# Row maxima 22 steps ahead of the scores, their transposes in the ring, and a new table of events, in a two-layer cross-attention kernel

## The chip, the cores and the metric

The kernel runs on one core of a Trainium2 chip. The metric is the time of one execution on the device in microseconds. The kernel before took 1521.48 us (median of three runs, 1520.74 to 1533.31); the execution that was profiled took 1526.53 us.

## The reference, cut to what matters

Sixteen items, each with `x` and `ctx` of 256 channels by 512 positions, go through two attention layers. The mask is all ones in this data, but the kernel handles any.

```python
# layer 1: 16 heads of 16 channels, scores 512 x 512 for each head
q, k, v = Wq @ x + bq, Wk @ ctx + bk, Wv @ ctx + bv      # all 256 x 512, then cut into heads
attn = softmax(where(mask, q.T @ k * 0.25, -inf), axis=keys)
mean, ex2 = attn @ v, attn @ (v * v)
x1 = (instance_norm(x, mask) * sqrt(relu(ex2 - mean**2)) + mean) * mask
# layer 2: one head of 32 channels over x1 and the same ctx
q2, k2, v2 = W1q @ x1 + b1q, W1k @ ctx + b1k, W1v @ ctx + b1v
out = softmax(q2.T @ k2) @ v2 + x1
```

## The kernel before, in words

**The pipeline.** Every engine has its own program in order, and semaphores join them. The program runs over iterations `b`; one iteration holds 22 blocks `m`, and in it the engines work on several items at once: layer 1's scores of item `b`, the row maxima of item `b + 1`, the projections of items further ahead, layer 2 of the items before. The table `AT` (line 33) says at which block an event of item `d` stands: event `when` falls into block `when % 22` of iteration `d + when // 22`. `STACK_LOADS` (line 51) does so for the loads of the score operands, and `UNITS` (line 29) says how many steps of the attention sum stand in each block.

**A block on TensorE.** It issues three jobs into the *ring* (three slots of PSUM, line 184), then the block's steps of the attention sum into `att` (line 520), then at most one *filler* into the single tile `spare` (line 445): a projection of q, k, v, k2, q2 or v2, one of layer 2's four score matmuls `s2`, or a quarter of its output `o2`. A ring job is a score step `st` (line 491), freed by ScalarE's exp (line 565); a step of row maxima `mx` (line 507), freed by VectorE's reduction (line 852); or a transpose `t2` of layer 2's probabilities (line 441). A tile is claimed when the job three before it in the ring, or the one before it in `spare`, has been freed.

**The scores.** They are exact to fp32 by splitting q and k into two parts; the parts go to DRAM (lines 298) and come back as stacked rows in `q_stack` and `k_stack` (line 277), a *half* of eight heads' pairs at a time. Scores are computed transposed, keys on partitions, so each query's maximum must be subtracted as an extra row of the operand. Hence `mx` runs ahead of `st`: the maxima of 16 steps, one half of an item, are transposed (`shift`, line 456), negated and split by VectorE (lines 807 and 809), stored to DRAM and loaded back as two rows of `q_stack` (lines 285 and 292). Steps 0 and 16 of `st` wait for them. Before the change, `mx` of item `b + 1` runs beside `st` of item `b`, 32 steps ahead.

**From layer 1 to layer 2.** Each four attention steps end a pair of heads: ScalarE copies `att` (line 651), SyncE stores it (line 312). After the eighth, the denominators are gathered (line 322), inverted (line 863), stored (line 337) and loaded back spread over partitions (line 345). VectorE multiplies `mean` (line 872) and `ex2` with them; `x1`, q2, the four `s2`, the transposes `t2` and the output `o2` follow, and VectorE adds each half of it to `x1` (line 940).

**Queues.** SyncE issues the DMAs of the score path and of the moments; ScalarE issues the loads of `x`, `ctx` and the mask, the mask rows of `k_stack` (line 578) and the store of the result.

Of the kernel before, what the change touches and what calls it, by code (L numbers as in the profile page):

```python
# [15 lines left out]
STRIP = 64  # L16
ROW_MASK = D * len(Q_PARTS)
# [15 lines left out]
AT = {  # L33
# [3 lines left out]

    "load q": -51, "load k": -58, "load maskrow 0": -32, "load maskrow 1": -21, "load v": -9, "load x": 22,
    "load ctx 1": 17, "mask": 24, "x sums 0": 26, "x sums 1": 27, "mean^2": 32, "sqrt": 34, "scale 0": 47,
    "result": 55,  # L40

    "v^2": -4, "mask x 0": 25, "mask x 1": 25,

    "invert": 26, "stats": 29, "mean": 30, "ex2": 31, "var": 33, "x scale": 36, "x shift": 37, "x mask": 38,
    "scale 1": 47,

    "store k": -39, "store q": -46, "shift 0": -7, "shift 1": 4, "gather dens": 24, "gather mean": 25,
    "gather ex2": 26, "spread inv": 27,
}

STACK_LOADS = {0: {-33: 2, -32: 1, -31: 1, -30: 2, -29: 1, -28: 1, -27: 2, -26: 1, -25: 1},
               1: {-21: 2, -20: 1, -19: 2, -18: 1, -17: 2, -16: 1, -15: 2, -14: 1}}
assert all(sum(_by.values()) == 4 * len(Q_PARTS) for _by in STACK_LOADS.values())
BIG = {AT["t2", _n] % BLOCKS: ("t2", -(AT["t2", _n] // BLOCKS), _n) for _n in range(2)}
FILLERS = {_when % BLOCKS: (*_job[:1], -(_when // BLOCKS), _job[1]) for _job, _when in AT.items()
           if isinstance(_job, tuple) and _job[0] != "t2"}
# [13 lines left out]
assert len(JOBS) % RING == 0 and len(SPARE_JOBS) == 18  # L70
# [5 lines left out]
FIRST, LAST = -3, B + 1  # L76
# [26 lines left out]
SEQUENCE, SPARE_SEQUENCE = in_order(JOBS), in_order(SPARE_JOBS)  # L103
# [9 lines left out]
def build(nc, x_in, ctx_in, mask_in, wqT, bq, wkT, bk, wvT, bv, w1qT, b1q, w1kT, b1k, w1vT, b1v, out):  # L113
# [13 lines left out]
    with ctx:  # L127
# [23 lines left out]
        w1q_sb, w1k_sb = sb("w1q_sb", [P, CH, P], fp32), sb("w1k_sb", [P, CH, P], fp32)  # L151
        bq_sb, bk_sb = sb("bq_sb", [P, CH], fp32), sb("bk_sb", [P, CH], fp32)
        b1q_sb, b1k_sb = sb("b1q_sb", [P, 1], fp32), sb("b1k_sb", [P, 1], fp32)
# [22 lines left out]
        q2, k2 = sb("q2", [P, T], fp32r), sb("k2", [P, T], fp32r)  # L176
# [11 lines left out]
        ONES = 1 + 2 * len(k_stack)  # L188
        CONSTS = 2 + 2 * len(q_stack) + len(values)
# [55 lines left out]
        def _(sp):  # L245
            for dst, src, into in ((wq_sb, wqT, wq_in), (wk_sb, wkT, wk_in)):
                sp.dma_start(dst[:, :, :], src.rearrange("(c p) o -> p c o", p=P)).then_inc(into, 16)
            for dst, src, into in ((bq_sb, bq, wq_in), (bk_sb, bk, wk_in)):
                sp.dma_start(dst[:, :], src).then_inc(into, 16)
            sp.dma_start(mask_u8[:, :], mask_in).then_inc(mask_u8_in, 16)  # L250
            sp.wait_ge(wk_in, 32)
# [4 lines left out]
            sp.wait_ge(consts, CONSTS)  # L256
            sp.wait_ge(ones_made, ONES)
# [3 lines left out]
            sp.wait_ge(maskrow_out, 16)  # L261

            def load_stack(d, p, half, first, count):
                if first == 0:
                    sp.wait_ge(*made["st"].after(d - 2, 16 * half + 16))
# [83 lines left out]
            def body(b, p):  # L349
                for m in range(BLOCKS):  # L350
# [24 lines left out]
                    if d is not None:  # L375
                        spread_inverses(d)
# [599 lines left out]
```

## Time and profile before

| | |
|---|---|
| median of three runs | 1521.48 us |
| profiled execution | 1526.53 us, its span 1524.4 us |
| TensorE (matmul) busy | 1377.0 us, 90% |
| VectorE busy, ScalarE busy | 919.1 us and 919.9 us, 60% each |
| mean granted clock | 0.939 of full speed |
| DMA | 121 GB/s over the span |
| first score step | at 95.29 us |

In the timeline rows below, the columns are: start in us, duration in us, engine, line, operation, output and inputs, shapes, how many instructions were merged, and in brackets how long the engine was idle ahead of it and what ended that. Queue entries (`SPq`) are DMA issues: their time is that of issuing, not of the transfer. Matmuls overlap, so their place is read from start to start.

### The profile page before, as it was taken

To read this page: it belongs to the slowest core of one execution; us is meant where nothing else is said; L and a number is where in the kernel's file an instruction comes from. 1 tells how busy PE (TensorE), PEld (TensorE's weight loads), DVE (VectorE), ACT (ScalarE), POOL (GpSimd) and SP (SyncE) were. 2 spreads that over 40 slices of the span, in tenths; PEclk is the share of its full clock that TensorE was granted. 3 is DMA by queue.
4 is the path that set the end of the run, shared out by engine and by line. 5 is a ranking of instruction groups with operands and counts; after the bars stand their busy time and mean duration, and the time that the engine had idled before them with its cause. 6 is when DMAs were issued, how large, how long until landed. Compare 5 with 4: busy or idle time off the path is not lost.

```text
span 1524.4 us, 16850 instructions
## 1 busy us (share of the span) xinstructions
PE 1377.0 (90%) x5600; PEld 521.6 (34%) x5600; DVE 919.1 (60%) x1078; ACT 919.9 (60%) x1297; POOL 166.4 (11%) x124
## 2 busy tenths in 40 slices
PE   4699979999989999999999999999998999898865
PEld 1233233333334333333434333343433333332232
DVE  3566666676666666666667657666765666663232
ACT  1046656666666756666675756667675666567642
POOL 5010101010101101010110201010010100000000
PEclk7589989999999999999999999999999999899986
DMA  5836554455354444546446444535535443412120
GB/s 153 183 89 157 131 139 116 140 131 153 98 159 117 120 132 123 148 116 152 114 121 161 118 130 127 145 95 155 137 112 138 126 135 87 98 58 75 42 80 14
DMA packets 111445, 183.88 MB, mean 121 GB/s; under 512 B 19040, under 2 KB 24688, under 8 KB 111232
## 3 DMA queue, kind: packets, MB, share of 16 engines
q1 hardware_dynamic: 82432, 130.90, 33.8%
q10 hardware_dynamic: 28928, 51.91, 11.5%
q8 instruction: 45, 0.74, 0.2%
q14 instruction: 40, 0.33, 0.1%
HBM read 121.91 MB, written 60.85 MB: 120 GB/s over the span
## 4 chain that ended last, share of the span: by engine, by line
PE 70%; DMA 11%; DVE 4%; SPq 3%; issue 3%; ACT 2%; ACTq 0%; DVEq 0%
PE att L520 26%; PE spare L416 10%; PE ring L491 8%; PE ring L507 8%; PE spare L424 7%; PE spare L430 7%; DMA shift<-neg_max 5%; DMA inv_den<-inv_dram 4%; PE spare L467 2%; DMA inv_dram<-dens 2%; DVE row_max L852 2%; SPq L329 2%; PE ring L441 1%; DVE x L940 1%; SPq L277 1%
## 5 line engine op out<-in xcount | busy, mean ns | idle before, releaser
L852 DVE TENSOR_REDUCE row_max<-ring 128x2 f32<-128x1024 f32 x512 | 609.4, 1220 | 289.7 <-PE ring L507 284.6
L565 ACT ACTIVATE probs<-ring 128x1024 f32<-128x1024 f32 x512 | 507.2, 1024 | 190.0 <-PE ring L491 186.1
L520 PE MATMUL att<-probs,values 128*33 128x512 f32 x2048 | 522.6, 616 | 5.8 <-ACT raw L651 4.6
L491 PE MATMUL ring<-q_stack,k_stack 51*128 51x512 f32 x1024 | 226.9, 442 | 32.0 <-DVE row_max L852 31.4
L507 PE MATMUL ring<-k_stack,q_stack 49*128 49x512 f32 x1024 | 230.7, 451 | 14.2 <-DVE row_max L852 6.7
L520 PEld LDWEIGHTS att<-probs,values 128*33 128x33 f32 x2048 | 90.8, 111 | 231.5 <-issue 221.5
L430 PE MATMUL spare<-probs2T,values 128*128 128x512 f32 x256 | 138.2, 668 | 29.2 <-DVE x L940 26.3
L491 PEld LDWEIGHTS ring<-q_stack,k_stack 51*128 51x128 f32 x1024 | 97.6, 189 | 147.3 <-DVE row_max L852 77.9
L507 PEld LDWEIGHTS ring<-k_stack,q_stack 49*128 49x128 f32 x1024 | 98.7, 190 | 130.7 <-issue 69.3
L758 POOL TENSOR_TENSOR split_k<-split_k 128x512 fp32r<-128x512 f32 x32 | 40.8, 1274 | 609.9 <-ACT split_k L660 609.8
L651 ACT ACTIVATE raw<-att 128x512 f32<-128x512 f32 x128 | 77.2, 603 | 30.6 <-PE att L520 30.4
L416 PE MATMUL spare<-ctx_k,wk_sb 128*128 128x512 f32 x128 | 77.9, 739 | 15.2 <-DMA bq_sb<-bq_dram 7.6
L430 PEld LDWEIGHTS spare<-probs2T,values 128*128 128x128 f32 x256 | 47.4, 204 | 117.6 <-issue 76.9
L416 PE MATMUL spare<-xs,wq_sb 128*128 128x512 f32 x128 | 69.0, 665 | 13.1 <-DMA xs<-x_dram 7.1
L935 DVE TENSOR_REDUCE stats<-spare 128x1 f32<-128x512 f32 x64 | 44.3, 692 | 59.2 <-PE spare L467 59.2
L622 ACT ACTIVATE probs<-spare,stats 128x512 f32<-128x512 f32 x64 | 44.0, 688 | 56.8 <-DVE stats L935 55.7
L658 ACT ACTIVATE split_q<-spare,bq_sb 128x512 fp32r<-128x512 f32 x32 | 22.0, 688 | 88.9 <-PE spare L416 88.9
L776 POOL TENSOR_TENSOR xs<-xs,mask_b 128x512 f32<-128x512 f32 x32 | 40.0, 1270 | 294.5 <-ACT mask_b L692 294.5
L758 POOL TENSOR_TENSOR split_q<-split_q 128x512 fp32r<-128x512 f32 x32 | 40.8, 1274 | 285.5 <-ACT split_q L660 285.5
L424 PE MATMUL spare<-w1v_sb,ctx_v 128*128 128x256 f32 x256 | 63.8, 392 | 1.5 <-DVE x L940 0.8
L424 PE MATMUL spare<-wv_sb,ctx_v 128*128 128x256 f32 x256 | 64.8, 397 | 0.3 <-ACT values L636 0.3
L872 DVE TENSOR_TENSOR mean<-mean,inv_den 128x512 f32<-128x512 f32 x32 | 20.7, 688 | 64.7 <-DMA inv_den<-inv_dram 64.7
(69 smaller groups left out, 1009.7 us busy)
## 6 DMA issues: line engine op xcount, KB each, us to landing
q_stack<-parts_q SPq DMA_DIRECT2D x192, 128.0 KB, 3.8
k_stack<-parts_k SPq DMA_DIRECT2D x192, 128.0 KB, 4.0
moments_dram<-raw SPq DMA_DIRECT2D x256, 66.0 KB
xs<-x_dram ACTq DMA_DIRECT2D x32, 512.0 KB, 3.6
parts_q<-split_q SPq DMA_DIRECT2D x32, 512.0 KB, 3.4
parts_k<-split_k SPq DMA_DIRECT2D x32, 512.0 KB, 6.6
ctx_v<-ctx_dram ACTq DMA_DIRECT2D x32, 512.0 KB, 3.8
ctx_k<-ctx_dram ACTq DMA_DIRECT2D x16, 512.0 KB, 8.4
```

The lines of the kernel that those rows point to most:

```text
L416: last = nc.tensor.matmul(dst, w[:, c, cols], data[:, c, :], start=(c == 0), stop=(c == CH - 1))
L424: last = nc.tensor.matmul(dst[:, j * C:j * C + C], data[:, c, kb * P:kb * P + P], w[:, c, :], start=(c == 0), stop=(c == CH - 1))
L430: last = nc.tensor.matmul(spare[:, :], values2[:, mb, n * P:n * P + P], probs2T[:, mb, :], start=(mb == 0), stop=(mb == KB - 1))
L491: last = nc.tensor.matmul(ps[:, a, :], k_stack[p][rows, h, kb * P:kb * P + P], q_stack[p][rows, h, :], start=True, stop=True)
L507: last = nc.tensor.matmul(ps[:, a, :], q_stack[o][rows, h, qb * P:qb * P + P], k_stack[o][rows, h, :], start=True, stop=True)
L520: last = nc.tensor.matmul(att[STRIP * a:STRIP * a + COLS, :], values[p][:, kb, HALF * a + h, :], probs[h % 2][:, kb, a, :], start=(kb == 0 ...
L565: nc.scalar.activation(probs[h % 2][:, kb, :, :], slot("st", b, t), ACT.Exp, scale=SCALE).then_inc(exp_done.sem, 1)
L622: nc.scalar.activation(probs2[:, n, :], spare[:, :], ACT.Exp, bias=stats2[:, 0, n:n + 1], accum_out=stats2[:, 1, n:n + 1]).then_inc(exp2_d ...
L651: nc.scalar.activation(raw[j % 2][:, :], att[:, :], ACT.Copy).then_inc(att_copied.sem, 1)
L758: nc.gpsimd.tensor_tensor(out=splits[n][:, half, 1, :], in0=splits[n][:, half, 1, :].bitcast(fp32), in1=splits[n][:, half, 0, :].bitcast(f ...
L852: nc.vector.reduce_max(row_max[:, t // 16, :, t % 16], slot("mx", d, t), axis=AX.X).then_inc(max_done.sem, 2)
L935: nc.vector.reduce_max(stats2[:, 0, n:n + 1], spare[:, :], axis=AX.X, negate=True).then_inc(max2_done.sem, 1)
```

## The change

All of it is order and place; only k2 and q2 lose work.

- `mx` runs 22 steps ahead of `st`, not 32: beside score step `t` stands the step of maxima `t + 21` of the same item, or `t - 11` of the next.
- The transposes `shift` go into the ring, after the block's filler, instead of `spare`.
- The first item's k and q (`START`) are projected through the ring before the loop, which starts an iteration later (`FIRST` is -2); their bias activations and splits stand there too. Of the q stack only the first buffer's rows of ones are set ahead of them.
- k parts are loaded ahead of q parts, and the mask rows are issued by SyncE between the two, no longer by ScalarE.
- Store and load of the shift rows, and of the inverses, are events of their own, so SyncE no longer stands still between the two.
- q2 and k2 have three groups of 32 rows instead of four; k2 needs one correction by VectorE instead of two.
- `AT`, `UNITS` and `STACK_LOADS` have new numbers; ScalarE copies a pair's moments ahead of its loads of the block.

```diff
-UNITS = (2, 2, 1, 1, 1, 1, 2, 1, 1, 1, 1, 2, 1, 1, 2, 2, 1, 1, 2, 2, 2, 2)
+UNITS = (2, 1, 2, 1, 2, 1, 1, 2, 1, 0, 1, 1, 1, 2, 1, 3, 0, 3, 1, 2, 2, 2)
...
+LEAD = 21
...
-    "ex2": 26, "spread inv": 27,
...
+    "store inv": 26, "load inv": 29,
...
-SCORES = [_job for _t in range(STEPS) for _job in (("st", 0, _t), ("mx", 1, _t))]
+SCORES = [_job for _t in range(STEPS)
+          for _job in (("st", 0, _t), ("mx", (_t + LEAD) // STEPS, (_t + LEAD) % STEPS))]
...
-    BLOCK_JOBS.append(_jobs + SCORES[_next:_next + _count])
+    BLOCK_JOBS.append(_jobs + SCORES[_next:_next + _count] + ([SHIFTS[_m]] if _m in SHIFTS else []))
...
-FIRST, LAST = -3, B + 1
+FIRST, LAST = -2, B + 1
...
+START = [("k", 0, 0), ("k", 0, 1), ("q", 0, 0), ("q", 0, 1)]
+SEQUENCE = START + in_order(JOBS)
...
+                if first == 6:
+                    sp.wait_ge(*maskrow_in[half].after(d, 0))
+                    for row in (ROW_MASK, STRIP + ROW_MASK):
+                        sp.dma_start(k_stack[p][row:row + 1, here, :].bitcast(fp32),
...
-                    n, a, j = load // 6, load // 3 % 2, load % 3
+                    n, a, j = 1 - load // 6, load // 3 % 2, load % 3
+                    if load == 6:
+                        sp.wait_ge(*parts_out[0].after(d, 32))
...
-            def load_shift(d, p, half):
+            def store_shift(d, p, half):
...
+            def load_shift(d, p, half):
                 sp.wait_ge(*shift_out[half].after(d, 16))
...
+            def shift(b, kind, off, n):
+                d = b + off
+                ps = claim(b, kind, off, n)
+                pe.wait_ge(*max_done.after(d, 32 * n + 32))
+                nc.tensor.transpose(ps[0:32, 0, 0:P], row_max[:, n, :, :].rearrange("p a r -> p (a r)"),
+                                    ident[:, :]).then_inc(made[kind].sem, 1)
...
+            act.wait_ge(wk_in, 32)
+            for half in range(2):
+                part_1(1, "k", 0, half, bk_sb, slot("k", 0, half)[:, 0, :])
...
-                for lo in (32, 96):
-                    last = nc.vector.scalar_tensor_tensor(
...
+                nc.vector.scalar_tensor_tensor(out=k2[32:64, :], in0=spare[32:64, :], scalar=b1k_sb[32:64, :],
```

What the order becomes is seen at three places. The first is TensorE's start of the program (`ring<-k_stack,q_stack` is `mx`, `ring<-q_stack,k_stack` is `st`, `wv_sb` marks the projection of v). Before:

```order
L416 MATMUL spare<-ctx_k,wk_sb 128x512 x2
L416 MATMUL spare<-xs,wq_sb 128x512 x4
L416 MATMUL spare<-ctx_k,wk_sb 128x512 x4
L416 MATMUL spare<-xs,wq_sb 128x512 x4
L507 MATMUL ring<-k_stack,q_stack 128x512 x14
L416 MATMUL spare<-ctx_k,wk_sb 128x512 x2
L507 MATMUL ring<-k_stack,q_stack 128x512 x26
```

Now:

```order
L452 MATMUL ring<-ctx_k,wk_sb 128x512 x4
L452 MATMUL ring<-xs,wq_sb 128x512 x4
L452 MATMUL spare<-ctx_k,wk_sb 128x512 x2
L553 MATMUL ring<-k_stack,q_stack 128x512 x20
L452 MATMUL spare<-ctx_k,wk_sb 128x512 x2
L553 MATMUL ring<-k_stack,q_stack 128x512 x4
```

The first maxima come after five projections of 128 columns of weights, not seven (two matmuls each), and of the second item only one stands ahead of them.

The second is SyncE's queue in one iteration, from the gathers of the moments to the shift rows of the second half. Before:

```order
L329 DMA mean<-moments_dram 128x1x512 x2
L277 DMA q_stack<-parts_q 16x4x512
L329 DMA ex<-moments_dram 128x1x512 x2
L285 DMA shift<-neg_max 32x2x128
L292 DMA q_stack<-shift 2x2048 x2
L277 DMA k_stack<-parts_k 16x4x512 x2
L337 DMA inv_dram<-dens 128x64
L345 DMA inv_den<-inv_dram 128x1x512 x2
```

Now:

```order
L364 DMA inv_dram<-dens 128x64
L356 DMA mean<-moments_dram 128x1x512 x2
L302 DMA k_stack<-parts_k 16x4x512 x2
L339 DMA moments_dram<-raw 33x512 x2
L302 DMA k_stack<-parts_k 16x4x512 x2
L375 DMA inv_den<-inv_dram 128x1x512 x2
L302 DMA k_stack<-parts_k 16x4x512
L310 DMA shift<-neg_max 32x2x128
L293 DMA k_stack<-maskrow 1x4x512 x2
L302 DMA q_stack<-parts_q 16x4x512
L319 DMA q_stack<-shift 2x2048 x2
```

The inverses now go out and come back ahead of the shift rows, and other transfers stand between a store and its load.

The third is TensorE around the transpose of the second half's maxima (`ident,row_max`; `w1k_sb` is k2, `probs2T` is `o2`). Before:

```order
L416 MATMUL spare<-ctx_v,w1k_sb 128x512 x2
L507 MATMUL ring<-k_stack,q_stack 128x512 x2
L491 MATMUL ring<-q_stack,k_stack 128x512 x2
L507 MATMUL ring<-k_stack,q_stack 128x512 x2
L520 MATMUL att<-probs,values 33x512 x2
L456 MATMUL spare<-ident,row_max 32x128
```

Now:

```order
L479 MATMUL spare<-probs2T,values 128x512 x2
L539 MATMUL ring<-q_stack,k_stack 128x512 x2
L553 MATMUL ring<-k_stack,q_stack 128x512 x2
L539 MATMUL ring<-q_stack,k_stack 128x512 x2
L566 MATMUL att<-probs,values 33x512 x2
L498 MATMUL ring<-ident,row_max 32x128
```

The transpose followed k2 by one block in the same tile; now it stands in block 8, between the two halves of `o2`, in a tile of the ring, and score step 16 is the eighth score job after it, where it was the 21st.

## Rows read from the trace of the kernel before

**Rows 1.** The page: span and instructions.

```profile
span 1524.4 us, 16850 instructions
```

**Rows 2.** Windows: length, busy time of PE, PEld, DVE, ACT, POOL; clock, DMA.

```profile
346.73:431.53 84.80, 82.92 (x351) 31.73 (x351) 56.72 (x68) 57.14 (x82) 9.46 (x8) 0.98 0.50 135
...
867.33:958.02 90.69, 85.61 (x350) 32.26 (x350) 56.80 (x68) 57.14 (x82) 9.45 (x8) 0.94 0.47 126
...
704.00:780.00 76.00, 75.35 (x327) 28.59 (x323) 50.50 (x58) 50.72 (x71) 8.26 (x7) 1.00 0.52 136
```

**Rows 3.** Timeline of PE at the second half's transpose, three iterations.

```profile
174.03 0.28 PE L456 MATMUL spare<-ident,row_max 128*32 128x128 f32 x1 [0.45 <-DVE k L842]
...
695.42 0.29 PE L456 MATMUL spare<-ident,row_max 128*32 128x128 f32 x1 [0.48 <-DVE k L842]
696.68 0.50 PE L491 MATMUL ring<-q_stack,k_stack 51*128 51x512 f32 x2 [0.97 <-DVE row_max L852]
...
697.81 0.50 PE L491 MATMUL ring<-q_stack,k_stack 51*128 51x512 f32 x2 [0.39 <-DVE row_max L852]
698.24 1.92 PE L520 MATMUL att<-probs,values 128*33 128x512 f32 x4
700.09 2.72 PE L416 MATMUL spare<-ctx_k,wk_sb 128*128 128x512 f32 x4
...
1391.62 0.28 PE L456 MATMUL spare<-ident,row_max 128*32 128x128 f32 x1 [1.17 <-DVE k L842]
```

**Rows 4.** Timeline of DVE and of PE at the second part of o2.

```profile
891.39 1.29 DVE L872 TENSOR_TENSOR mean<-mean,inv_den 128x512 f32<-128x512 f32 x2 [5.18 <-DMA inv_den<-inv_dram]
...
893.40 3.78 PE L430 MATMUL spare<-probs2T,values 128*128 128x512 f32 x4 [3.50 <-DVE x L940]
```

**Rows 5.** Timeline of SyncE's queue: shift rows of both halves, load of inverses.

```profile
871.60 0.38 SPq L285 DMA_DIRECT2D shift<-neg_max  x1
...
878.50 0.54 SPq L292 DMA_DIRECT2D q_stack<-shift  x2
...
883.13 1.22 SPq L345 DMA_DIRECT2D inv_den<-inv_dram  x2
...
921.84 0.32 SPq L285 DMA_DIRECT2D shift<-neg_max  x1
...
923.41 0.52 SPq L292 DMA_DIRECT2D q_stack<-shift  x2
```

**Rows 6.** Timeline of PE: one block without a wait, and the next.

```profile
733.25 0.51 PE L507 MATMUL ring<-k_stack,q_stack 49*128 49x512 f32 x2
...
735.14 1.98 PE L416 MATMUL spare<-ctx_k,wk_sb 128*128 128x512 f32 x4
737.06 0.50 PE L491 MATMUL ring<-q_stack,k_stack 51*128 51x512 f32 x2
```

**Rows 7.** Timelines of PE, SyncE's queue and DVE: from the start to the first score step.

```profile
7.64 3.75 PE L416 MATMUL spare<-ctx_k,wk_sb 128*128 128x512 f32 x4 [7.64 <-DMA bq_sb<-bq_dram]
...
24.94 3.29 SPq L298 DMA_DIRECT2D parts_k<-split_k  x2
...
32.10 2.68 SPq L277 DMA_DIRECT2D q_stack<-parts_q  x6
...
50.83 8.02 DVE L852 TENSOR_REDUCE row_max<-ring 128x2 f32<-128x1024 f32 x7 [31.19 <-PE ring L507]
...
95.29 0.50 PE L491 MATMUL ring<-q_stack,k_stack 51*128 51x512 f32 x2 [0.63 <-DVE row_max L852]
```

**Rows 8.** Timelines of ACT and PE: layer 2's scaling and its first transpose.

```profile
869.91 1.33 ACT L686 ACTIVATE probs<-probs,stats 128x512 f32<-128x512 f32 x2 [2.41 <-DVE stats L917]
...
874.12 1.04 PE L441 MATMUL ring<-ident,probs 128*128 128x128 f32 x8
```

**Rows 9.** Timeline of DVE behind the last item's scores.

```profile
1460.56 1.52 DVE L842 SCALAR_TENSOR_TENSOR k<-spare,b1k_sb,k 32x512 fp32r<-32x512 f32 x2 [5.10 <-ACT k L729]
...
1463.12 0.55 DVE L863 RECIPROCAL dens<-dens 128x64 f32<-128x64 f32 x1
```

More of the change, by code:

```diff
@@ L16 @@
 STRIP = 64
+P1 = 3 * D1
 ROW_MASK = D * len(Q_PARTS)
@@ L53 @@
+    "x mask": 39, "scale 1": 46, "store k": -30, "store q": -22, "store shift 0": -4, "store shift 1": 8,
+    "load shift 0": -2, "load shift 1": 10, "gather dens": 22, "gather mean": 26, "gather ex2": 24,
+    "store inv": 26, "load inv": 29,
+}
+STACK_LOADS = {0: {-28: 1, -26: 1, -24: 2, -21: 2, -20: 3, -19: 3},
+               1: {-19: 1, -18: 1, -17: 1, -16: 2, -15: 1, -13: 1, -12: 2, -10: 1, -9: 1, -7: 1}}
 assert all(sum(_by.values()) == 4 * len(Q_PARTS) for _by in STACK_LOADS.values())
@@ L54 @@
 BIG = {AT["t2", _n] % BLOCKS: ("t2", -(AT["t2", _n] // BLOCKS), _n) for _n in range(2)}
+SHIFTS = {AT["shift", _n] % BLOCKS: ("shift", -(AT["shift", _n] // BLOCKS), _n) for _n in range(2)}
 FILLERS = {_when % BLOCKS: (*_job[:1], -(_when // BLOCKS), _job[1]) for _job, _when in AT.items()
-           if isinstance(_job, tuple) and _job[0] != "t2"}
+           if isinstance(_job, tuple) and _job[0] not in ("t2", "shift")}
 O2_REST = {(_m + 1) % BLOCKS: (_off, _n) for _m, (_kind, _off, _n) in FILLERS.items() if _kind == "o2"}
@@ L75, with behind @@
 assert len(PAIR_END) == HALF
-FIRST, LAST = -3, B + 1
+FIRST, LAST = -2, B + 1
+def behind(event, other):
+    return -((AT[other] - AT[event]) // BLOCKS) - 1
 def exists(d):
@@ L373, in body @@
                         gather(d, parity(p, when), ex2, 1, ex2_in)
-                    d = due(b, m, AT["spread inv"])
-                    if d is not None:
-                        spread_inverses(d)
-                    for half in range(2):
-                        when = AT[f"shift {half}"]
-                        d = due(b, m, when)
-                        if d is not None:
-                            load_shift(d, parity(p, when), half)
                     when = AT["store q"]
@@ L389, in body @@
                         store_parts(1, d, parity(p, when))
+                    for half in range(2):
+                        loaded = 0
+                        for when, count in STACK_LOADS[half].items():
+                            d = due(b, m, when)
+                            if d is not None:
+                                load_stack(d, parity(p, when), half, loaded, count)
+                            loaded += count
             iterations(sp, body)
@@ L545, in body @@
                         kind, off, n = FILLERS[m]
-                        if exists(b + off):
+                        if exists(b + off) and (kind, b + off, n) not in START:
                             filler(b, kind, off, n)
@@ L551, in body @@
                             out2(b + off, n, (2, 3)).then_inc(made["o2"].sem, 1)
+                    if m in SHIFTS and exists(b + SHIFTS[m][1]):
+                        shift(b, *SHIFTS[m])
+            for kind, _, n in START:
+                start(kind, n)
             iterations(pe, body)
@@ L600, in loads @@
                 if d is not None and not (d == 0):
-                    act.wait_ge(*x_scaled.after(d - 4, 2))
+                    act.wait_ge(*made["q"].after(d - 1, 2))
+                    act.wait_ge(*x_scaled.after(d + behind("load q", "load x"), 2))
                     act.dma_start(xs[:, :, :], rows(x_in, d)).then_inc(xq_in.sem, 16)
@@ L604, in loads @@
                 if d is not None:
-                    if exists(d + 1):
-                        act.wait_ge(*made["v"].after(d + 1, 2))
+                    before = d + behind("load ctx 1", "load v")
+                    if exists(before):
+                        act.wait_ge(*made["v"].after(before, 2))
                     act.dma_start(ctx_v[:, :, :], rows(ctx_in, d)).then_inc(ctx1_in.sem, 16)
@@ L783, in body @@
                             part_rest(1, b + off, half)
-            pool.wait_ge(consts, CONSTS)
+            pool.wait_ge(consts, VALUES_READY)
+            for n in (1, 0):
+                for half in range(2):
+                    part_rest(n, 0, half)
             iterations(pool, body)
@@ L801, in shift_rows @@
             def shift_rows(d, half):
-                ps = spare[0:32, 0:P]
+                ps = slot("shift", d, half)[0:32, 0, 0:P]
                 dve.wait_ge(*made["shift"].after(d, half + 1))
```

226 lines of the change are left out of this document (116 added, 110 removed), and 6 rows, old and new, of the table AT.

## The prediction

> **What bounds the kernel now.** I read the page's totals first, then windows of one iteration each, then the timeline at each place where TensorE waits, and last the queue that feeds it. The span is 1524.4 us [rows 1]; with the 2.1 us around it the profiled execution took 1526.5, which is 0.33% above the median of 1521.48. I sum against the span, add 2.1 and take off 0.33%.
>
> TensorE is the bound in the middle: from 704 to 780 us it is busy for 75.35 of 76 us at full clock [rows 2]. A block there has no hole: 733.25 to 737.06, that is 3.81 us, of which the filler alone is 1.92 [rows 6]. VectorE and ScalarE are busy for about 57 us of an iteration [rows 2], so they cost only where they are late at a place. Between the same event of iterations 1 and 15 (174.03 and 1391.62) lie 14 iterations of 86.97 us on average [rows 3], yet the best of those shown takes 84.80 and a bad one 90.69 [rows 2]. The time divides at these marks into A, 95.29 to the first score step [rows 7]; B, 78.7 to 174.03; C, 1217.6; D, 132.8 to the end of the span.
>
> What one iteration would take without a wait: even the best one contains the waits around the second half's transpose, 0.48 + 0.97 + 0.39 = 1.84 us, and after them four attention matmuls that take 1.92 where 1.05 is usual, and a projection of 2.72 where 1.98 is usual [rows 3, 6]: the granted clock is down to its lower level there and costs 1.6 more. So 84.8 - 1.8 - 1.6 = 81.3 us (81.4 by these figures). Some iterations are lighter: the first of the 14 has no output of layer 2 behind it (about 10.6 us, by five and a half fillers of 1.92), the last two have three and four projections fewer (5.8 and 7.7). That makes 14 x 81.3 - 24 = 1114 us of work in C; **103.6 us, 7.4 per iteration, are waits and what the clock does after them.** The largest is in rows 4: VectorE stands 5.18 us for the inverses before it can multiply `mean`, the addition of the first half of `o2` is queued behind that, and TensorE waits 3.50 us for the tile and then runs at half clock (3.78 for what takes 1.98). The inverses are late because SyncE is: it stores the shift rows at 871.60, can load them only at 878.50, and comes to the inverses after that, at 883.13; they reach VectorE at 891.39 [rows 4, 5].
>
> **The change, part by part.**
>
> *The start (A).* Before, maxima start at 50.83 after VectorE has waited 31.19 us, and run at 8.02 / 7 = 1.15 us each [rows 7]. Now the k parts come first. Two projections at half clock end at 7.64 + 2 x 3.75 = 15.1 [rows 7]; with the activations and the split I take 18 for the store (estimate; 24.94 before). From store to first load were 32.10 - 24.94 = 7.2 us, so loads start at about 25; twelve at 2.68 / 6 = 0.45 are 5.4, the mask rows about 1, and some 3.5 until the last has landed: maxima start at 35. Bounds: 31 with the clock up, 42 if the q parts, which are projected behind k, are late by another 7.2. Sixteen maxima are 18.4 us; the 32 of before took 44.5 instead of 36.8, so I add half of those 7.7 for the projections in between, and get 57. Then transpose, negation, store (1.57 to 6.9 us from issue to load [rows 5]) and landing: some 8. First score step at 66, between 60 and 76, instead of 95.29: **-29**.
>
> *Work that moves out of the start.* Eleven maxima now run beside the last item's scores instead of alone, at most 11 x 0.51 = 5.6 us, at least nothing; I take 3.3, since matmuls of one block overlap by a third. Three projections that stood in the start now stand in C: 3 x 1.92 = +5.8.
>
> *Transposes in the ring, k2 in three parts.* The transpose no longer follows k2 in `spare` by one block: there VectorE's two corrections (1.52 [rows 9]) had to end first. This takes away the 1.84 and, I think, the 1.6 behind it. What is late next: the transpose waits for a slot of the ring, freed by the exp of a step issued a whole block earlier, and VectorE's negation of 0.6 us holds the maxima behind it. Between nothing and 0.6 per half; the rows nearest are the 0.39 and 0.97 of rows 3, so I take 0.3 a half, 0.6 an iteration. In return the shift rows have less time. After the transpose of the second half come block 9 (no attention step, a filler: 2.8 us), block 10 (3.8) and one score job, 6.9 us. Alone, the store takes 1.57 us to the load [rows 5]; 0.7 for VectorE, 0.5 to issue and some 2.5 to land make 5.3. So it fits by 1.6 us. The first half has four us more.
>
> *The mask rows* move from ScalarE's queue to SyncE's, four issues an iteration of at most 0.5 us; SyncE waits mostly on ScalarE's copies, so they are hidden, and with that cover gone they would delay a load by 2 us that has ten to spare.
>
> *Inverses.* They are inverted in block 3, stored in 4, loaded in 7, needed in 9. From the load's issue to use were 891.39 - 883.13 = 8.3 us [rows 4, 5] with other large transfers around; blocks 7 and 8 and the maxima of 9 give 4.7 + 2.2 + 2.5 = 9.4, and `mean` now stands behind the addition of the first half of `o2` on VectorE. So the 3.50 of rows 4 goes, with the 1.8 behind it. If inverses are late by 2 us, the ring's three tiles still cover part of it.
>
> *What the new table makes late.* Layer 2's scaling of the probabilities stands one block later for ScalarE relative to the transposes: it ended at 871.24, and the transpose began at 874.12 [rows 8], a spare of 2.9 us. Now `t2` stands in block 4, not 5, one block of 3.8 less. So a wait of 0.9 is left, 0.4 more at the second, since ScalarE copies late. With 0.6 from above, and half of a clock fall of 1.6 as in rows 3, the loss is 0.9 + 0.4 + 0.6 + 0.8 = 2.7; I take **3 us per iteration in place of 7.4**. Bounds: 1 (nothing but the ring) and 7.4 (as before).
>
> *The end (D).* The inversion of the last item stood behind k2's corrections, 1460.56 to 1463.12 [rows 9]; now it is ahead of k2: -2.6. One transposition less behind k2: -3 (1.17 of waiting in rows 3, the rest its clock). With the 3.3 of maxima: 132.8 - 2.3 = 130.5.
>
> *The sum.* A 66, B 78.7 - 0.7 (fewer waits at its start) = 78, C 1114 + 5.8 + 14 x 3 = 1161.8, D 130.5: 1436.3. With 2.1 and less 0.33%: **1434 us.**
>
> **The rivals.**
>
> *One wait takes the other's place.* TensorE is in order and the ring has three tiles; a schedule this full may lose as much at new places, above all where block 4 wants `t2` and block 9 has no attention step. For it: 7.4 us are lost now although no engine is over 70% busy. Against it: the two largest losses have one cause each, and both are moved. C is then 1223, the time 1495.
>
> *The start stays bound by transfers.* The loads of half a stack, not the projections, may set it: in rows 7 18 us pass between the first load and the first maxima. But what stood between were the second item's projections in TensorE's order. With the first score step at 80: 1448.
>
> *The shift rows are late: slower.* When the queue is loaded, the store takes 878.50 - 871.60 = 6.9 us to the load, not 1.57 [rows 5]. In the new order the load of the inverses stands one block ahead of the store on that queue. With 6.9 and a landing of 4 us the rows come 6.9 + 0.7 + 0.5 + 4 = 12.1 after the transpose and score step 16 waits 5.2, then runs at half clock for 2 to 3 more, in 15 iterations: about 8 x 15 = 120 on top of the forecast, 1554. It decides from 6.9 us on; to make the kernel no faster the round trip must take about 11. Against it: the inverses are issued some 7 us ahead of the store, and need 8.3 by the worst row. The Trainium skill (DMA: Bandwidth & Descriptors, Queues, rings and completion order) says that on each DMA engine descriptors of one queue are consumed in ring order; by that rule a shift store waits for all that SyncE issued before it, mask rows included, while ScalarE's queue takes turns with it. Rows 5 agree: 6.9 behind the gathers, 1.57 without. By the rule this rival decides wherever SyncE issues in bursts, and the forecast holds where the queue has run empty.
>
> *Better still.* Losses of 1 us: 1406.
>
> **How the numbers follow.** Forecast (losses of 2 to 5, start of 60 to 72) 0.57; the waits stay 0.17; the start gains half 0.10; better 0.10; late shift rows 0.06. The likeliest gives 1434, by itself 1415 to 1468. The range leaves out the slow case, the best half of the better one and the upper part of the staying waits: 1404 to 1496. Run to run this kernel can tell about 1%, 15 us, from no change: faster than 1506 is 0.89, within it 0.05, slower 0.06.
>
> **What will show it.** First score step near 66 in the timeline; maxima from 35. The mark of the second half's transpose without a wait for k2, and followed by matmuls at full clock. No wait of the second part of `o2` for the addition; VectorE's wait for the inverses under 1 us. Iterations of 84 to 85 us. TensorE's largest new wait at `t2` for ScalarE's scaling, about 1 us. Step 16 waiting for the shift rows more than 1 us an iteration, or iterations over 87, would prove the forecast wrong.

## The result, and the profile after

The changed kernel takes 1476.2 us (median of four, 1468.9 to 1488.0) against 1527.4 for the kernel before beside it: a ratio of **0.968, interval 0.962 to 0.974**. The forecast was 1434, the range 1404 to 1496. The profiled execution took 1468.88 us, with a span of 1467.1: 57.3 less than [rows 1], 30.8 more than the 1436.3 of the forecast's sum. By the forecast's marks (the first score step, and the second half's transpose of iterations 1 and 15, now at 162.35 and 1360.07), 31.7 of the 57.3 us come from the start, 19.9 from the 14 iterations (86.97 to 85.55 us each) and 5.7 from the stretches ahead of them and behind.

The waits of TensorE, changed kernel (us in all, how often, the longest):

```profile
PE ring L539 <- DMA q_stack<-shift: 38.6, 15, 4.3
PE ring L553 <- DMA q_stack<-parts_q: 11.3, 1, 11.3
...
PE ring L490 <- ACT probs L732: 6.8, 13, 3.3
...
PE ring L539 <- DVE row_max L906: 3.1, 7, 0.8
PE ring L553 <- DVE row_max L906: 2.7, 7, 0.7
...
PE spare L479 <- DVE x L994: 1.7, 2, 0.8
```

The wait for k2 is gone, `o2` (L479) waits 1.7 us in all, `t2` (L490) half a microsecond an iteration. One wait is new and more than three times as long as the next: 38.6 us for the shift rows, 1.5 of it at the first score step, the rest in 14 iterations at score step 16. The start, in TensorE's timeline (start, duration, instruction, in brackets the idle time before it):

```profile
5.60 5.60 PE L452 MATMUL ring<-ctx_k,wk_sb 128*128 128x512 f32 x8 [5.60 <-DMA bk_sb<-bk_dram]
...
34.63 1.65 PE L553 MATMUL ring<-k_stack,q_stack 49*128 49x512 f32 x6 [11.30 <-DMA q_stack<-parts_q]
...
63.60 0.50 PE L539 MATMUL ring<-q_stack,k_stack 51*128 51x512 f32 x2 [1.50 <-DMA q_stack<-shift]
```

TensorE's maxima start at 34.63, the first score step at 63.60; [rows 7] had VectorE's first maximum at 50.83 and the step at 95.29. Now the place of the new wait, in the iteration of 818 to 906 us; first SyncE's queue:

```profile
836.00 0.34 SPq L364 DMA_DIRECT2D inv_dram<-dens  x1
836.39 1.28 SPq L356 DMA_DIRECT2D mean<-moments_dram  x2
...
847.00 1.22 SPq L375 DMA_DIRECT2D inv_den<-inv_dram  x2
848.26 0.46 SPq L302 DMA_DIRECT2D k_stack<-parts_k  x1
850.19 0.31 SPq L310 DMA_DIRECT2D shift<-neg_max  x1
...
857.12 0.54 SPq L319 DMA_DIRECT2D q_stack<-shift  x2
```

then VectorE and TensorE:

```profile
856.63 1.29 DVE L926 TENSOR_TENSOR mean<-mean,inv_den 128x512 f32<-128x512 f32 x2 [4.25 <-DMA inv_den<-inv_dram]
...
849.18 0.28 PE L498 MATMUL ring<-ident,row_max 128*32 128x128 f32 x1
...
859.55 0.80 PE L539 MATMUL ring<-q_stack,k_stack 51*128 51x512 f32 x2 [2.76 <-DMA q_stack<-shift]
...
860.70 1.92 PE L566 MATMUL att<-probs,values 128*33 128x512 f32 x4
862.55 3.78 PE L473 MATMUL spare<-w1v_sb,ctx_v 128*128 128x256 f32 x8
```

The inverses, stored at 836.00, can be loaded only at 847.00; the shift store goes out 3.2 us behind that load and can be loaded again after 6.93 us. Step 16 waits 2.76. The attention matmuls behind it take 1.92 us where 1.05 is usual, the projection 3.78 where the same line takes 1.99 at 868.15: the granted clock is at the lower of its two levels, 1.2 GHz (on average 0.52 of full speed from 860.70 to 866.40, and 1.00 in the 5.6 us behind that), and this costs another 2.7 us. The windows of a good and of a bad iteration (length, busy time of PE, PEld, DVE, ACT, POOL, clock, DMA):

```profile
648.17:733.04 84.87, 82.89 (x351) 31.70 (x350) 55.93 (x66) 57.09 (x81) 9.46 (x7) 0.98 0.53 134
818.01:905.64 87.63, 84.51 (x351) 32.63 (x350) 56.03 (x66) 57.09 (x81) 9.45 (x7) 0.96 0.53 130
```

### The profile page after: what moved, and what is told of

It reads as the page before. It is cut to its first block, busy times and chain, and to the rows that moved or that the text cites. A ratio compares the mean times of both kernels' runs of the same rounds, so it can differ in the third digit from the quotient of the medians.

```text
span 1467.1 us, 16794 instructions
## 1 busy us (share of the span) xinstructions
PE 1356.3 (92%) x5600; PEld 521.5 (36%) x5600; DVE 909.6 (62%) x1062; ACT 918.5 (63%) x1298; POOL 166.6 (11%) x124
## 4 chain that ended last, share of the span: by engine, by line
PE 78%; DMA 11%; ACT 5%; DVE 3%; issue 2%; SPq 1%; POOL 0%; ACTq 0%; DVEq 0%; POOLq 0%
PE att L566 30%; PE spare L452 10%; PE ring L539 10%; PE spare L473 9%; PE ring L553 9%; DMA shift<-neg_max 6%; PE spare L479 5%; PE ring L490 2%; DMA q_stack<-shift 2%; PE spare L515 2%; ACT probs L615 1%; DVE row_max L906 1%; ACT probs L732 1%; DMA inv_dram<-dens 1%; SPq L302 1%
## 5 line engine op out<-in xcount | busy, mean ns | idle before, releaser
L566 PE MATMUL att<-probs,values 128*33 128x512 f32 x2048 | 514.8, 613 | 0.4
L539 PE MATMUL ring<-q_stack,k_stack 51*128 51x512 f32 x1024 | 229.9, 447 | 44.2 <-DMA q_stack<-shift 38.6
L553 PE MATMUL ring<-k_stack,q_stack 49*128 49x512 f32 x1024 | 231.8, 450 | 19.0 <-DMA q_stack<-parts_q 11.3
L479 PE MATMUL spare<-probs2T,values 128*128 128x512 f32 x256 | 127.7, 624 | 4.0 <-issue 2.3
L683 ACT ACTIVATE values<-spare 128x512 f32<-128x512 f32 x32 | 19.1, 598 | 96.1 <-PE spare L473 64.5
L473 PE MATMUL spare<-w1v_sb,ctx_v 128*128 128x256 f32 x256 | 77.2, 453 | 1.5 <-DVE x L994 0.8
L479 PEld LDWEIGHTS spare<-probs2T,values 128*128 128x128 f32 x256 | 44.4, 192 | 78.5 <-issue 75.1
L473 PEld LDWEIGHTS spare<-w1v_sb,ctx_v 128*128 128x128 f32 x256 | 55.5, 229 | 45.4 <-issue 33.6
L452 PE MATMUL spare<-ctx_k,wk_sb 128*128 128x512 f32 x120 | 62.4, 644 | 5.0 <-DMA ctx_k<-ctx_dram 5.0
L452 PE MATMUL spare<-xs,wq_sb 128*128 128x512 f32 x120 | 59.5, 618 | 0.1
```

The source lines that it names most:

```text
L452: last = nc.tensor.matmul(dst, w[:, c, cols], data[:, c, :], start=(c == 0), stop=(c == CH - 1))
L473: last = nc.tensor.matmul(dst[:, j * C:j * C + C], data[:, c, kb * P:kb * P + P], w[:, c, :], start=(c == 0), stop=(c == CH - 1))
L479: last = nc.tensor.matmul(spare[:, :], values2[:, mb, n * P:n * P + P], probs2T[:, mb, :], start=(mb == 0), stop=(mb == KB - 1))
L539: last = nc.tensor.matmul(ps[:, a, :], k_stack[p][rows, h, kb * P:kb * P + P], q_stack[p][rows, h, :], start=True, stop=True)
L553: last = nc.tensor.matmul(ps[:, a, :], q_stack[o][rows, h, qb * P:qb * P + P], k_stack[o][rows, h, :], start=True, stop=True)
L566: last = nc.tensor.matmul(att[STRIP * a:STRIP * a + COLS, :], values[p][:, kb, HALF * a + h, :], probs[h % 2][:, kb, a, :], start=(kb == 0 ...
```

## The experiments

"Trip" is the time from the second half's shift store to its load on SyncE's queue, median of the 16 items; "step 16" TensorE's whole wait for shift rows (of it, at the first score step, 3.4 us in e9, 2.7 in e3 and e10, at most 1.7 in the others); "iteration" the mean of the 13 between the first layer-2 score matmuls of items 0 and 13 in TensorE's timeline; ratios are to the kernel before, run beside each.

| kernel | ratio (interval) | trip | step 16 | iteration |
|---|---|---|---|---|
| before | 1 | 6.89 | 0 | 87.1 |
| changed | 0.968 (0.962-0.974) | 6.37 | 38.6 | 85.6 |
| e1 inverses on ScalarE's queue | 0.982 (0.976-0.988) | 6.65 | 12.9 | 86.7 |
| e2 inverses behind the shift rows | 0.941 (0.935-0.947) | 3.99 | 5.3 | 82.5 |
| e3 mask rows on ScalarE's queue | 0.965 (0.958-0.971) | 5.83 | 31.2 | 84.1 |
| e4 old table, new program | 1.044 (1.039-1.049) | 5.93 | 0 | 91.8 |
| e5 as e1, mean late | 0.975 (0.970-0.980) | 6.60 | 41.2 | 86.5 |
| e6 inverses early, ScalarE's queue | 0.965 (0.962-0.968) | 5.75 | 12.0 | 84.7 |
| e7 before + transposes in ring | 1.024 (1.020-1.028) | 6.90 | 0 | 88.6 |
| e8 before + loads split off | 1.021 (1.014-1.028) | 8.04 | 0 | 88.4 |
| e9 as e2, transpose in block 7 | 0.938 (0.932-0.945) | 5.53 | 9.2 | 82.5 |
| e10 an eighth of the inverses | 0.929 (0.923-0.936) | 3.69 | 8.1 | 81.5 |
| e11 = e2 + e3 | 0.934 (0.926-0.942) | 3.76 | 5.9 | 82.1 |
| e12 as e7, transpose in block 4 | 1.016 (1.007-1.026) | 3.02 | 0 | 87.5 |

### What delays the shift rows

**e2**, inverses behind the shift rows:

```diff
-    "load inv": 29, ... "mean": 31, ... "mean^2": 32, ... "ex2": 33, "var": 34,
+    "load inv": 32, ... "mean": 33, ... "mean^2": 34, ... "ex2": 34, "var": 35,
```

> The load of the inverses stays on SyncE's queue but is issued behind the load of the shift rows (block 10 instead of 7); mean, its square, ex2 and the variance follow two, two, one and one blocks later. Theory (the load ahead is the delay): TensorE's wait for the shift rows falls under 10 us in all; VectorE's wait for the inverses stays near the 54.6 us of the changed kernel or grows, and 1 us an iteration may come back at o2: 1425 to 1455. Rival (something else on the way of the shift rows: stack loads, mask rows, the moments): the wait stays above 25 us, 1465 to 1485 or more.

1426.2 us. Its waits of TensorE and its queue at one item:

```profile
PE ring L539 <- DVE row_max L906: 6.6, 15, 1.1
...
PE ring L539 <- DMA q_stack<-shift: 5.3, 5, 2.2
```

```profile
665.35 0.30 SPq L310 DMA_DIRECT2D shift<-neg_max  x1
...
669.29 0.54 SPq L319 DMA_DIRECT2D q_stack<-shift  x2
670.01 1.29 SPq L375 DMA_DIRECT2D inv_den<-inv_dram  x2
```

The trip is 3.9 us here, and step 16 waits in four iterations only. The span is 1425.5, 41.6 less than the changed kernel's: iterations of 82.5 instead of 85.6. VectorE's wait for the inverses fell as well, from 54.6 to 40.5 us, which was not expected. So the inverses' load ahead of the shift store is the larger part of the delay; what is left, 3.99 in the median, is still more than the 1.6 of the first half. Whether the load's place in the queue is the reason, the next two tell.

**e1**, the same load from ScalarE's queue, block 8:

```diff
-    "load inv": 29,
+    "load inv": 30,
-                    sp.dma_start(inv_den[:, half, :], ...
+                    act.dma_start(inv_den[:, half, :], ...
```

> The load of the inverses is issued from ScalarE's queue, one block later (block 8), not from SyncE's; all else as in the changed kernel. Theory (order in the queue): the shift rows are late because their store stands behind that load on SyncE's queue. Then the shift store is loaded again within 2 to 3 us instead of 6.9, TensorE's wait at score step 16 falls from 38.6 us in all to under 8, the slow matmuls behind it go, iterations fall from 85.6 to about 83, and the time to 1420 to 1440. Rival (shared engines): the same bytes move at the same moment, whatever queue they come from, so the store is slowed as before, step 16 keeps 2 us or more an iteration and the time stays at 1465 to 1485.

1491.4 us, slower than the changed kernel. Step 16 waits 12.9 us, more than the theory's 8, less than the rival's 2 us an iteration, and for another reason than either gave. TensorE's first wait and VectorE's:

```profile
PE ring L524 <- DVE row_max L902: 42.6, 17, 5.6
PE ring L524 <- DMA q_stack<-shift: 12.9, 6, 2.6
```

```profile
DVE mean L922 <- DMA inv_den<-inv_dram: 78.8, 16, 7.3
```

Now VectorE stands for the inverses, issued a block later, and the maxima queued behind `mean` hold the ring. The trip itself did not shrink. **e5** takes that cover away: e1 with `mean` and what follows as late as in e2.

> As e1 (the inverses loaded from ScalarE's queue in block 8), but mean, its square, ex2 and the variance stand as late as in e2, so that VectorE is not held by the inverses and the maxima behind it are not either. Theory after e1 (the transfers share the engines, the queue does not matter): while the 512 KB of inverses are in flight the shift store takes 5.5 to 7 us to the load whichever queue they came from; step 16 waits 30 us or more in all, 1455 to 1480. Rival (order in SyncE's queue after all, e1 having hidden it behind VectorE): store to load under 3 us, step 16 under 10 us in all, 1420 to 1440.

1478.3 us, within the theory's 1455 to 1480: the rival, order in the queue, falls. Both queues, TensorE and VectorE at one item:

```profile
859.58 0.61 ACTq L647 DMA_DIRECT2D inv_den<-inv_dram  x1
860.23 0.58 ACTq L647 DMA_DIRECT2D inv_den<-inv_dram  x1
```

```profile
861.22 0.30 SPq L310 DMA_DIRECT2D shift<-neg_max  x1
...
867.98 0.55 SPq L319 DMA_DIRECT2D q_stack<-shift  x2
```

```profile
870.72 0.79 PE L524 MATMUL ring<-q_stack,k_stack 51*128 51x512 f32 x2 [2.90 <-DMA q_stack<-shift]
```

```profile
873.18 1.28 DVE L922 TENSOR_TENSOR mean<-mean,inv_den 128x512 f32<-128x512 f32 x2
```

`mean` waits for nothing, the inverses come from the other queue, and a store of 32 KB still takes 6.76 us (6.60 in the median) with 2 x 256 KB issued 1 to 1.6 us before it. Step 16 waits 41.2 us in all. What counts is that the transfers are under way together, not which queue they came from. The Trainium skill (DMA: Bandwidth & Descriptors, Queues, rings and completion order) says that both issuing engines' queues are rings on the same 16 engines and that a transfer's semaphore counts up only after every earlier write of that DMA engine has landed, across its queues. The traces agree: medians of 6.60 us behind a load from the other queue, 6.37 behind one from its own. Whether that rule or plain sharing of bandwidth makes the 6.60, no run here separates.

**e10** leaves the inverses' load where it was and cuts it to 64 of 512 columns (part of the result is left out).

```diff
-                    sp.dma_start(inv_den[:, half, :], inv_dram[..., :] ...
+                    sp.dma_start(inv_den[:, half, 0:64], inv_dram[..., 0:64] ...
```

> The changed kernel, with the inverses' load cut to 64 of the 512 columns of each row (the same rows and issues, 256 bytes for 2 KB each; the other columns hold ones, so this part of the result is left out). Order and times of all issues stay. Theory (what delays the shift store is the traffic of the inverses that is under way with it): store to load falls from 6.4 to 2 to 4 us, step 16 waits under 10 us in all instead of 38.6, VectorE's wait for inverses falls by half, 1420 to 1440. Rival (it is the other transfers, the stack loads of blocks 3 to 7, or the number of descriptors): the trip stays over 5 us, the wait over 25, 1455 or more.

1414.8 us. The trip is 3.69, step 16 waits 8.1 in all, iterations take 81.5. It is the bytes, then, not the issues. In its windows one iteration without waits, at full clock:

```profile
542.55:623.99 81.44, 81.10 (x351) 31.27 (x350) 56.01 (x66) 56.98 (x81) 9.46 (x7) 1.00 0.53 133
```

That is the 81.3 us that the forecast worked out for an iteration without a wait.

**e6** stores (block 4) and loads (block 6) the inverses from ScalarE's queue.

```diff
-    "store inv": 26, "load inv": 29,     (SyncE)
+    "store inv": 26, "load inv": 28,     (ScalarE)
```

> The inverses are stored (block 4) and loaded (block 6) from ScalarE's queue, which holds nothing else there, so that they do not queue behind the gathers and stack loads of SyncE (10.3 us from store to landing in the changed kernel, 2.9 before). All other events stay. Theory (the inverses are only late, and on the way of the shift rows because they are late): they land before the shift store is issued; VectorE's wait for them falls under 25 us, step 16 waits under 10 us, 1420 to 1440. Rival (ScalarE, in order, stands for inversion and landing, and its exps stand behind that): TensorE waits 1 to 2 us an iteration for probs instead, 1445 to 1470.

1463.6 us, a ratio of 0.965 against 0.968, not told apart. The time is the rival's (1445 to 1470), its mechanism only in part. The load came only some 3 us earlier in its iteration, 6.4 us ahead of the shift store instead of 3.2 (medians), since the store of the inverses still took 9.6 us to land (median; 10.3 in the changed kernel), now from ScalarE's queue, beside SyncE's gathers and stack loads. That fits e5's finding. Nor is a lead of 6.4 us enough: the trip is still 5.75. Step 16 waits less, 12.0 us, but TensorE waits for maxima (18.0 us) and exps (11.2 us) in its place.

**e3** gives the mask rows back to ScalarE's queue, **e11** does so on e2.

```diff
-                        sp.dma_start(k_stack[p][row:row + 1, here, :] ... maskrow_dram ...
+                    act.dma_start(k_stack[p][row:row + 1, 4 * half:4 * half + 4, :] ... maskrow_dram ...
```

> The mask rows go back to ScalarE's queue, at the blocks of the changed kernel. Theory: they are a quarter of a microsecond of transfer between shift store and shift load and cost nothing: wait at step 16 within 8 us of 38.6 in all, time within 0.5% of the changed kernel (1469 to 1484). Rival (every issue on SyncE between store and load counts, about 0.4 us each): the wait falls by 1 us an iteration and the time by 15 to 20 us, 1456 to 1461.

> e2 and e3 together: inverses loaded behind the shift rows, mask rows from ScalarE's queue. Theory: with the shift rows no longer waited for, the mask rows cost nothing on either queue; the start is some 4 us later, as in e3, and the time 1420 to 1435, not different from e2's 1426. Rival (the mask rows on SyncE cost 1 to 1.5 us an iteration, as the marks of e3 against the changed kernel suggest): 1405 to 1415.

1464.3 and 1423.1 us; ratios 0.965 against 0.968 and 0.934 against 0.941, each pair within its intervals. e3's median lies below its theory's 1469 to 1484, e11's within its theory's range. The iterations of e3 are 1.5 us shorter and step 16 waits 31.2 us, those of e11 are 0.4 shorter than e2's; against that, the first score step comes 6.1 and 2.4 us later. The ratios can't tell this apart: whether the mask rows cost something on SyncE's queue stays open.

### What the ring and the new blocks are worth

**e4** is the changed program with the table of before.

```diff
-LEAD = 21
+LEAD = 32
-    ("k", 0): -42, ... ("shift", 0): -4, ("shift", 1): 8, ...
+    ("k", 0): -53, ... ("shift", 0): -8, ("shift", 1): 3, ...
```

> The changed program with the order of before: maxima 32 steps ahead, the events, attention steps and stack loads at the blocks of before, the shift rows stored and loaded in one block, the inverses too. What is left of the change: first q and k through the ring, transposes in the ring, mask rows from SyncE, k2 and q2 in three parts. Theory (the new blocks pay for about half): maxima start near 35 but all 32 run ahead, first score step at 80 to 85; no wait for k2, but the waits of o2 stay near 26 us and VectorE's for the inverses too; iterations 84.5 to 86, time 1480 to 1500. Rival (the blocks gain only what the late shift rows take back): iterations of 84 or less and a time at or below the changed kernel's 1476.

1583.4 us, slower than the kernel before: both expected times fell. The first score step is at 83.02, as expected, so of the 31.7 us of the start 12.3 come from q and k through the ring and the order of the loads, 19.4 from the lead of 21 steps and the rest of the table. But iterations cost 91.8 us, and of that e7 explains a part; the rest was not taken apart. **e7** takes the transposes alone, on the kernel before:

```diff
-    BLOCK_JOBS.append(_jobs + SCORES[_next:_next + _count])
+    BLOCK_JOBS.append(_jobs + SCORES[_next:_next + _count] + ([SHIFTS[_m]] if _m in SHIFTS else []))
-                ps = spare[0:32, 0:P]
+                ps = slot("shift", d, half)[0:32, 0, 0:P]
```

> The kernel before with one part of the change: the two transposes of the maxima go through the ring, at their old blocks. Theory of the prediction: the wait for k2 and what the clock does behind it go (1.84 + 1.6 us), 0.6 comes, 2.8 us an iteration: a ratio of 0.97 to 0.98. Rival, after e4: at the old blocks the transpose takes a slot of the ring, the negation holds the maxima behind it, 2.5 us of new waits at the second half and 1 at the first: 1.00 to 1.03.

1551.4 us, 2.4% slower, as the rival said (1.00 to 1.03). VectorE and TensorE around the second half's transpose:

```profile
883.20 1.52 DVE L847 SCALAR_TENSOR_TENSOR k<-spare,b1k_sb,k 32x512 fp32r<-32x512 f32 x2 [2.58 <-ACT k L734]
884.74 2.36 DVE L857 TENSOR_REDUCE row_max<-ring 128x2 f32<-128x1024 f32 x2
...
887.34 0.88 DVE L925 TENSOR_SCALAR probs<-probs,stats 128x512 f32<-128x512 f32 x2
```

```profile
886.02 0.28 PE L449 MATMUL ring<-ident,row_max 128*32 128x128 f32 x1 [1.73 <-DVE row_max L857]
...
887.15 0.50 PE L510 MATMUL ring<-k_stack,q_stack 49*128 49x512 f32 x2 [0.42 <-DVE row_max L857]
888.78 0.79 PE L494 MATMUL ring<-q_stack,k_stack 51*128 51x512 f32 x2 [1.13 <-DVE neg_max L814]
889.50 1.92 PE L523 MATMUL att<-probs,values 128*33 128x512 f32 x4
891.36 3.55 PE L416 MATMUL spare<-ctx_k,wk_sb 128*128 128x512 f32 x4
```

k2's corrections still hold the transpose, only by a longer way: the maximum that frees its slot stands behind them on VectorE, and the negation stands behind the scaling of the probabilities. 3.3 us of waits and a clock fall replace the 1.84 of [rows 3]. I first took it for a matter of which engine frees the slot. **e9** moves the transpose, in e2, to a block where VectorE frees it:

```diff
-    ("shift", 1): 8,
+    ("shift", 1): 7,
```

> As e2, with one event moved: the transpose of the second half stands in block 7 of TensorE and VectorE, not 8 (its store stays in block 8 of SyncE). Block 8 begins with a score step, block 7 with a maximum, and the transpose takes the slot of the first job of its own block. Theory (it matters which engine frees that slot): in block 7 the slot comes free when VectorE has done a maximum of the same block, so new waits for row_max and for the negation of 0.7 to 2.5 us an iteration appear at the transpose and behind it, iterations rise from 82.4 to 83.5 to 86 and the time by 15 to 45 us over e2. Rival (the waits of e7 came from k2's corrections and the scaling ahead of the transpose on VectorE, not from the slot): under 0.4 us an iteration, time within 10 us of e2.

1427.0 us, as e2, with no new wait at the transpose: that theory falls. (The trip is longer than e2's, 5.53, with the inverses behind it here too; since the store goes out some 2 us earlier, 5.8 instead of 7.8 us behind the last stack loads, step 16 itself waits only 5.9 us in all.) **e12** leaves e7's ring and moves its transpose one block behind the corrections (`("shift", 1): 3` to `4`).

> As e7 (the kernel before with the transposes in the ring), the second half's transpose one block later, in block 4, behind k2's corrections and the scaling of the probabilities on VectorE (its store stays in block 4 of SyncE). Theory after e9 (not the ring but what VectorE has queued ahead of the maximum that frees the slot): the waits of 1.73, 0.42 and 1.13 us an iteration at that transpose go or fall under 0.5 each, iterations fall from 88.8 to 85 to 86.5, the ratio to 0.985 to 1.005. Rival (the ring's three slots are too few for a fourth job in a block anywhere in this order): waits of 2 us or more an iteration at the new place, 1.015 to 1.03.

The transpose now waits for nothing, but the score steps of block 3 wait in its place, for slots of the ring that VectorE's maxima free:

```profile
875.37 0.50 PE L494 MATMUL ring<-q_stack,k_stack 51*128 51x512 f32 x2 [1.74 <-DVE row_max L857]
...
876.50 0.55 PE L494 MATMUL ring<-q_stack,k_stack 51*128 51x512 f32 x2 [0.41 <-DVE row_max L857]
...
881.33 0.27 PE L449 MATMUL ring<-ident,row_max 128*32 128x128 f32 x1
```

These are 2.15 us, against 1.84 in the same blocks of the kernel before: moving the transpose away does not remove them. The ratio, 1.016, is the rival's (1.015 to 1.03), but its waits at the new place are not there; the iterations, 87.5 us, are nearly those of the kernel before, 87.1. In the timeline the maximum that step 875.37 waits for stands on VectorE behind k2's corrections (872.53 to 874.05), and the scaling of the probabilities starts only at 876.69. So it looks like VectorE's backlog from the corrections that stops the ring; no run takes the corrections away by themselves. The changed kernel halves the correction and moves it and the transposes apart; its waits for maxima are 3.1 + 2.7 us in the whole run.

**e8** splits only the loads off, on the kernel before:

```diff
-    "spread inv": 27,
+    "spread inv": 27, "load inv": 28, "load shift 0": -6, "load shift 1": 5,
```

> The kernel before with one part of the change: SyncE issues the load of the shift rows one block after their store and the load of the inverses one block after theirs, so that it does not stand for either. Theory (o2 waited because SyncE stood for the shift rows): the inverses are stored some 5 us earlier, o2's wait of 26 us in all and the half clock behind it go, 2 to 3 us an iteration: 0.97 to 0.985. Rival (the same engines carry all of it, so the inverses land no earlier, or the shift rows come later by as much): 0.99 to 1.01.

2.1% slower (1.014 to 1.028); both expectations fall. SyncE stands for the shift rows at their load as it stood behind their store; the trip grows to 8.04 us, with stack loads and the inverses' store now issued within it, and the inverses' load still comes behind it. `o2` waits 39.3 us in all.

## Why the prediction was right, and where it missed

The time lies in the range and the direction is right. The sum missed by 30.8 us of span, and one term is the cause: by the forecast's marks the start (A) took 2.4 us less than its sum, the stretches B and D together 2.7 less (the transposes that mark them stand five blocks later now, so they are taken together), and the 14 iterations (C) 35.9 more. By its own sign, step 16 waiting more than 1 us an iteration for the shift rows, the forecast's account of the iterations was wrong. By itself it gave 1415 to 1468; that 1476 still lies in the range is due to the part kept for waits that stay, not to the mechanism.

- **The step that failed: "So it fits by 1.6 us."** The shift rows' trip was costed at 1.57 us, from the row at 921.84 of [rows 5]. That is the first half's row. The second half's is 871.60 to 878.50, and its median over the 16 items of the kernel before was already 6.89. It cost nothing there, as the transpose stood eight blocks ahead of step 16; now it stands three ahead. The late shift rows were a rival, which had the wait and the transfer that causes it, at too high a price (8 us an iteration, 1554): measured are 38.6 us of waits in 15 places, some 2.6 each, and the lower clock behind them. e2, which takes most of them away, saves 41.6 us of span, 3.1 an iteration.
- **"The inverses are issued some 7 us ahead"**, the reason against that rival, was wrong too: 3.2 us in the median, since their store took 11 us (836.00 to 847.00; 10.3 in the median) to land. It would not have held either: in e6 they are issued 6.4 us ahead, and the trip is 5.75. The wait forecast for them, under 1 us, was wrong as well: VectorE waits 54.6 us in 14 iterations. TensorE does not feel it, as the addition of `o2` now stands ahead of `mean`; e1 shows the price when it does.
- **The order in SyncE's queue**, on which this rival was weighed, is not what decides: e5 has the same trip behind a load from the other queue. The mask rows, which the forecast counted among what the store waits for, are issued behind it (at 850.54, the store at 850.19).
- **The start**: 63.6 for 66, maxima at 34.6 for 35. The totals are right, but partly by luck, as steps within them cancel: the k parts are stored at 12.21, not 18, and loaded from 16.99, not 25; then the loads of the q parts come only at 25.61, 6.8 us behind their store, and TensorE waits 11.3 us for them. So loads and stores set the start, as one of the rivals had it, without the delay that it feared. From the transpose (58.35) to the step were 5.3 us where 8 stood.
- **`o2` and `t2`**: `o2`'s wait went as forecast; `t2` costs 0.5 us an iteration where 0.9 + 0.4 stood in the sum, and is not the largest new wait of TensorE that the forecast took it for.
- **The ring**: its waits are 0.4 us an iteration (0.6 forecast), but the ground given, that leaving `spare` takes the wait for k2 away, is half of it. At its old blocks the ring makes the kernel 2.4% slower (e7); the gain needs the new blocks.
- **The sum without the failed term**: e2's span of 1425.5 is 10.8 below the 1436.3 of the sum, so the other terms together were somewhat too cautious. Its iterations of 82.5 lie 1.0 above e10's 81.5; the forecast had allowed 3.
- **The median**: the forecast put it 0.33% below the profiled time, as before; this time it lies 0.5% above. That is 12 us of the distance from 1434 to 1476, and no mechanism.

## What to carry to other kernels

Cost a small transfer at the duration that it has at that place of the iteration, over all items, not at the best row of its kind; and before you move its consumer closer, ask how much slack hid it. Here another queue did not take a transfer out of another's way (e1, e5), and another time did: e2 moves one load, and the steps that use it, by up to three blocks and is, with e9 and e11, some 3% faster than the changed kernel (0.934 to 0.941 against 0.968). Parts of a reordering don't add up: the transposes in the ring and the split loads each made the kernel before some 2% slower.

## What the runs showed of the hardware

A store of 32 KB needs 1.6 us from issue to the load that waits for it in the first half (medians of 1.58 to 1.69 in all kernels), and 5.8 to 6.7 in the second with 512 KB of inverses issued 1.6 to 6.4 us before it, from either queue. With those moved behind it (e2, e11), or cut to 64 KB at the same number of issues (e10), 3.7 to 4.0; e9, where they are behind it too, has 5.53. The inverses are not the only load that does this: in the kernel before, where they come later, the store takes 6.89 us, issued 1.3 us behind the last two of four gathers of 256 KB; in e12, issued 5.3 us behind them, 3.02. Size alone does not decide: in e2 a store of the first half went out at 870.57, 2.7 us behind another load of 512 KB (`ctx_k`, ScalarE's queue, 867.90), and was back in 1.64 us. Windows of the changed kernel while the shift store is out (columns as above, the DMA engines' share last but one):

```profile
849.00:851.00 2.00, 2.00 (x10) 0.95 (x9) 1.82 (x4) 1.40 (x2) 0.00 (x0) 1.00 0.64 162
851.00:853.00 2.00, 2.00 (x8) 0.85 (x8) 1.38 (x2) 0.39 (x1) 0.00 (x0) 1.00 0.59 162
853.00:855.00 2.00, 2.00 (x10) 0.55 (x9) 0.00 (x0) 1.97 (x3) 0.00 (x0) 1.00 0.64 143
```

and of e2 under the `ctx_k` load:

```profile
869.00:870.50 1.50, 1.50 (x7) 0.40 (x5) 0.56 (x2) 1.27 (x3) 0.00 (x0) 1.00 0.86 197
```

The engines are 59 to 64% busy behind the inverses and 86% behind `ctx_k`: the delay is no lack of engines on the whole. The Trainium skill (DMA: Bandwidth & Descriptors, Why a DMA increments its semaphore by 16 and not by 1) says that a transfer is spread over the largest number of engines, up to 16, that divides the slowest dimension of both its sides; the inverses' source has 8 rows there, so by that rule they would keep 8 engines busy twice as long, and a store that uses all 16 would wait for those. The shares would fit it, but other transfers are under way in these windows too, no run here shows single engines, and a load of another shape was not tried, so it stays open.
